# A scan layer with a routed feed-forward: the last batch in two halves of the time axis, and its output stage on centred weights

**Profile.** How to read it: one execution, slowest core, us unless ns; L and a number is a source line. 1 busy time by engine, 2 the same in 40 slices (tenths; PEclk the granted TensorE clock), 3 DMA queues, 4 the chain that set the end, 5 groups by cost and what they waited for, 6 DMA issues and landing times.

```text
span 492.9 us, 3255 instructions
## 1 busy us (share of the span) xinstructions
PE 306.6 (62%) x934; PEld 159.9 (32%) x934; DVE 356.5 (72%) x357; ACT 170.2 (35%) x197; POOL 312.3 (63%) x244
## 2 busy tenths in 40 slices
PE   0742496747789784487975546966614678848700
PEld 0320232212435331433442132522314435636600
DVE  4039999999999999959999999999733302443630
ACT  1524647723447730623881221341001003313200
POOL 7026776693798874899887489894661240563753
PEclk9956599987589967568996657899755598987955
DMA  6994989974668872666975268872010046000000
GB/s 125 135 167 155 318 274 293 294 254 133 241 197 305 258 253 85 171 218 217 303 247 204 85 186 309 275 235 101 5 37 0 6 102 151 8 14 8 21 5 1
DMA packets 36093, 78.79 MB, mean 160 GB/s; under 512 B 11955, under 2 KB 17930, under 8 KB 36076
## 3 DMA queue, kind: packets, MB, share of 16 engines
q1 hardware_dynamic: 32796, 72.91, 46.8%
q0 software_dynamic: 3280, 5.69, 5.6%
HBM read 72.38 MB, written 7.71 MB: 162 GB/s over the span
## 4 chain that ended last, share of the span: by engine, by line
DVE 47%; POOL 13%; issue 12%; PE 11%; DMA 4%; another core or an unknown queue 3%; SPq 3%; DVEq 2%; ACT 2%; POOLq 1%; ACTq 0%
DVE h L935 25%; DVE Bp L927 11%; POOL prod L395 5%; POOL slots L450 4%; PE M L859 3%; DMA xs_in<-in_x_dram 3%; PE Cp L848 3%; SPq L280 2%; PE Yp L848 2%; DVE Cp L919 2%; DVEq L910 2%; DVE oh L999 1%; DVE delta L917 1%; DVE lrev L994 1%
## 5 line engine op out<-in xcount | busy, mean ns | idle before, releaser
L395 POOL TENSOR_TENSOR prod<-h,csb 128x1024 f32<-128x1024 f32 x64 | 151.4, 2374 | 58.3 <-DVE h L935 37.3
L744 PE MATMUL Yp<-prod,ident 128*128 128x512 f32 x256 | 152.9, 735 | 39.3 <-POOL prod L395 39.3
L935 DVE TENSOR_TENSOR_SCAN h<-dA,Bp 128x1024 f32<-128x1024 f32 x64 | 146.1, 2283 | 3.9 <-DVE Bp L927 0.4
L588 ACT ACTIVATE dA<-delta,aneg 128x1024 f32<-128x1024 f32 x64 | 72.2, 1143 | 113.9 <-DVE delta L917 55.8
L744 PEld LDWEIGHTS Yp<-prod,ident 128*128 128x128 f32 x256 | 54.6, 229 | 111.7 <-issue 59.3
L927 DVE TENSOR_TENSOR Bp<-Cp,bsb 128x1024 f32<-128x1024 f32 x64 | 78.9, 1232 | 2.2
L1102 DVE TENSOR_TENSOR dA<-M,b2s 128x320 f32<-128x320 f32 x8 | 3.9, 491 | 57.4 <-PE M L859 43.6
L450 POOL DMA_INDIRECT slots<-rows,slot x32 | 33.3, 1042 | 13.2 <-issue 12.9
L485 POOL DMA_INDIRECT out_dram<-dA,h x20 | 19.8, 992 | 29.5 <-DVE dA L1116 24.3
L598 ACT ACTIVATE bT<-M 65x512 f32<-65x512 f32 x16 | 9.4, 590 | 61.5 <-PE M L766 61.5
L753 PE MATMUL M<-woT,yt 128*128 128x64 f32 x64 | 13.3, 393 | 19.4 <-DVE yt L960 19.4
(11 more groups left out here) (225 smaller groups left out, 484.1 us busy)
## 6 DMA issues: line engine op xcount, KB each, us to landing
bsb<-bc_rows SPq DMA_DIRECT2D x64, 512.0 KB, 5.3
csb<-bc_rows SPq DMA_DIRECT2D x64, 512.0 KB, 5.3
slots<-fill POOLq DMA_DIRECT2D x1, 2620.0 KB
h<-slots SPq DMA_DIRECT2D x4, 327.5 KB, 4.7
out_dram<-rows POOLq DMA_DIRECT2D x4, 256.0 KB, 3.3
csb<-slots SPq DMA_DIRECT2D x3, 327.5 KB, 6.0
xs_in<-in_x_dram SPq DMA_DIRECT2D x1, 768.0 KB, 13.6
w1s<-in_L_ffn_w_dram SPq DMA_DIRECT2D x1, 512.0 KB
```

Of the source, the lines that this page charges most:

```text
L395: po.tensor_tensor(prod[:, k % 4, :], h[:, k % 3, :], csb[:, k % CSLOTS, :], ALU.mult).then_inc(s_pP, 1)
L588: ac.activation(dA[:, n % 3, :], delta[:, :], ACT.Exp, scale=aneg[:, n:n + 1]).then_inc(s_dA, 1)
L744: ins = te_.matmul(Yp[:, HB[q]], idn, prod[:, (16 * s + n) % 4, HB[q]], start=(n == 0), stop=(n == 15), skip_group_check=True)
L935: ve.tensor_tensor_scan(h[:, k % 3, :], dA[:, n % 3, :], Bp[:, :], 0.0, ALU.mult, ALU.add).then_inc(s_scan, 1)
```

**Old kernel.**

| what | value |
|---|---|
| time, median of 3 runs | 492.48 us (lowest 492.29) |
| profiled execution, its own time / its span | 494.67 us / 492.9 us |
| busy: PE / PEld | 306.6 us (62%) / 159.9 us (32%) |
| busy: DVE | 356.5 us (72%) |
| busy: ACT | 170.2 us (35%) |
| busy: POOL | 312.3 us (63%) |
| mean granted TensorE clock, share of full speed | 0.775 |
| chain that ended last: DVE / POOL / issue / PE | 47% / 13% / 12% / 11% |

**Task.**

```python
xn = LN(LN_c(x), ln_g, ln_b)                      # per token, over 64 channels
xi, z = split(xn @ in_proj_w.T)                   # 128 inner channels each
u = silu(causal_conv4(xi) + conv_b)
dt, Bm, Cm = split(u @ x_proj_w.T)
delta = softplus(dt @ dt_proj_w.T + dt_proj_b)
for n in range(16):                               # 16 states, each a scan over 1024 steps
    h[n] = scan(exp(delta * A[:, n]) * h + delta * u * Bm[n])
y = sum_n(h[n] * Cm[n]) + u * D
y = (y * silu(z)) @ out_proj_w.T + skip_scale * xn
x1 = x + (LN(y) * ln_g + ln_b) @ proj_w.T + proj_b
t = LN(x1); logits = t @ gate_w + gate_b          # 8 experts, top 1, capacity 640
out = x1 + prob * (relu(t_e @ w1[e] + b1[e]) @ w2[e] + b2[e])   # kept tokens only
```

**Modification.** The work is cut into five units in place of four batches: batches 0 to 2 whole, and batch 3 as two units of 512 steps each. ACT copies the last column of each state of the first half into a small tile, from which the scans of the second half start. The back is rebuilt: D*u enters the PSUM sum as a matmul with a diagonal matrix, the skip as a matmul into the output projection's PSUM, and the weights are centred (multiplied by I - 1/64) so that no mean has to be subtracted; squares are taken by ACT, DVE sums them, and ACT takes the inverse root as exp(-0.5 * ln). The second norm and the gate share one matmul of 72 columns, and the gate's bias is added afterwards. The last unit's back has its multiplies on DVE, and the separate functions for the last batch are gone.

```diff
-R_ONE, R_RES, R_PRB, R_ID, ROW = C, C + 1, 2 * C + 1, 2 * C + 2, 2 * C + 3
+R_RES, R_PRB, R_ID, ROW = C, 2 * C, 2 * C + 1, 2 * C + 2
+UNITS = [(b, 0, T) for b in range(B - 1)] + [(B - 1, 0, T // 2), (B - 1, T // 2, T // 2)]
+V = len(UNITS)
+CARRY = V - 2
...
+            def back(v, n):
+                b, t0, nt = UNITS[v]
+                if n == 4 and not last(v):
+                    pool.wait_ge(b_y2, v + 1)
+                    pool.wait_ge(b_rs, v + 1)
+                    po.tensor_tensor(n2[:, 0:nt, 0:C], y2[:, 0:nt, :], over(bs[:, 2, 0:nt], C), ALU.mult).then_inc(b_n2, 1)
+                if n == 14 and not last(v):
+                    pool.wait_ge(b_cg, quads(v + 1))
+                    pool.wait_ge(b_rs3, v + 1)
+                    po.tensor_tensor(lgm[:, 0:nt, :], cg[:, 0:nt, C:CG_W], over(bs[:, 12, 0:nt], E), ALU.mult)
+                    pool.drain()
+                    po.tensor_tensor(lgb[:, 0:nt, :], lgm[:, 0:nt, :], gb[:, :].unsqueeze(1).broadcast_to([P, nt, E]),
+                                     ALU.add).then_inc(b_lgb, 1)
+                    po.tensor_tensor(rows[:, 0:nt, 0:C], cg[:, 0:nt, 0:C], over(bs[:, 12, 0:nt], C),
+                                     ALU.mult).then_inc(b_h3, 1)
...
+            def decay(v, n):
+                k, c = N * v + n, span(v)
+                if k >= 3:
+                    act.wait_ge(s_scan, k - 2)
+                ac.activation(dA[:, k % 3, c], delta[:, c], ACT.Exp, scale=aneg[:, n:n + 1]).then_inc(s_dA, 1)
+
+            def carry(n):
+                k = N * CARRY + n
+                act.wait_ge(s_scan, k + 1)
+                ac.activation(hl[:, n:n + 1], h[:, k % 3, HALF - 1:HALF], ACT.Copy).then_inc(s_hl, 1)
+
+            def inverse_root(o, nt):
+                ac.activation(bs[:, o + 1, 0:nt], bs[:, o, 0:nt], ACT.Ln, scale=1.0 / C, bias=eps5[:, 0:1])
+                act.drain()
+                return ac.activation(bs[:, o + 2, 0:nt], bs[:, o + 1, 0:nt], ACT.Exp, scale=-0.5)
+
+            def back(v, n):
+                nt = UNITS[v][2]
+                if n == 2:
+                    act.wait_ge(b_op, v + 1)
+                    ac.activation(sq[:, 0:nt, :], tiles(M0[:, 0:nt * C], C, nt), ACT.Square).then_inc(b_sq, 1)
+                    if not last(v):
+                        ac.activation(y2[:, 0:nt, :], tiles(M0[:, 0:nt * C], C, nt), ACT.Copy).then_inc(b_y2, 1)
+                if n == 3:
+                    act.wait_ge(b_var, v + 1)
+                    inverse_root(0, nt).then_inc(b_rs, 1)
+                if n in (5, 6) and n - 5 < nt // 4:
+                    q = n - 5
+                    act.wait_ge(b_tr, quads(v) + q + 1)
+                    ac.activation(bT[:, HB[q]], M1[0:C + 1, :], ACT.Copy).then_inc(b_n2T, 1)
+                if n in (8, 9) and n - 8 < nt // 4:
+                    q = n - 8
+                    act.wait_ge(b_tr3, quads(v) + q + 1)
+                    ac.activation(bT[0:C, HB[q]], M1[0:C, :], ACT.Copy).then_inc(b_h3T, 1)
+                if n in (10, 11) and n - 10 < nt // 4:
+                    q = n - 10
+                    act.wait_ge(b_lg, quads(v) + q + 1)
+                    src = tiles(M1[:, 0:4 * CG_W], CG_W, 4)
+                    ac.activation(sq[:, 4 * q:4 * q + 4, :], src[:, :, 0:C], ACT.Square)
+                    ac.activation(cg[:, 4 * q:4 * q + 4, :], src, ACT.Copy).then_inc(b_cg, 1)
+                if n == 13:
+                    act.wait_ge(b_var3, v + 1)
+                    inverse_root(10, nt).then_inc(b_rs3, 1)
+                if n == 15:
+                    act.wait_ge(b_ld, v + 1)
+                    ac.activation(lex[:, 0:nt, :], ld[:, 0:nt, :], ACT.Exp).then_inc(b_ex, 1)
...
+            def add_state(v, n):
+                k, b = N * v + n, UNITS[v][0]
+                if n == 0:
+                    pe.wait_ge(b_yg, v)
+                    pe.wait_ge(f_silu, b + 1)
+                    for q in halves(v):
+                        te_.matmul(Yp[:, HB[q]], diagD[:, :], at_half(u, b, q), start=True, stop=False,
+                                   skip_group_check=True)
+                pe.wait_ge(s_pP, k + 1)
+                for q in halves(v):
+                    ins = te_.matmul(Yp[:, HB[q]], idn, prod[:, k % 4, HB[q]], start=False, stop=(n == 15),
+                                     skip_group_check=True)
                 ins.then_inc(s_sum, 1)
...
+                    pe.wait_ge(b_yg, v + 1)
+                    for t in range(nt):
+                        tok = slice((t0 + t) * P, (t0 + t + 1) * P)
+                        te_.matmul(M0[:, t * C:(t + 1) * C], yt[:, tok], woT[:, :], start=True, stop=False)
+                        ins = te_.matmul(M0[:, t * C:(t + 1) * C], xnT[0:C, b % 3, 3 + tok.start:3 + tok.stop], sk[:, :],
+                                         start=False, stop=True)
                     ins.then_inc(b_op, 1)
...
+                if n in (10, 11) and n - 10 < nq:
+                    q = n - 10
+                    pe.wait_ge(b_h3T, quads(v + 1))
+                    if q == 1:
+                        pe.wait_ge(b_cg, quads(v) + 1)
+                    for t in range(4):
+                        ins = te_.matmul(M1[:, t * CG_W:(t + 1) * CG_W], bT[0:C, (4 * q + t) * P:(4 * q + t + 1) * P],
+                                         cgw[:, :], start=True, stop=True)
+                    ins.then_inc(b_lg, 1)
...
-            def normed_tiles(f):
-                dve.wait_ge(n_z, 1 if first(f) else 2)
-                ve.tensor_copy(zt[:, :, 0:C], at_tiles(fz, f)).then_inc(f_z, 1)
...
+                if N * CARRY <= k - 3 < N * (CARRY + 1):
+                    dve.wait_ge(s_hl, k - 3 - N * CARRY + 1)
+                if v == CARRY + 1:
+                    dve.wait_ge(s_hl, n + 1)
                 dve.wait_ge(s_mul, k + 1)
                 dve.wait_ge(s_dA, k + 1)
+                ve.tensor_tensor_scan(h[:, k % 3, c], dA[:, k % 3, c], Bp[:, c],
+                                      hl[:, n:n + 1] if v == CARRY + 1 else 0.0, ALU.mult, ALU.add).then_inc(s_scan, 1)
...
-            def last_norm(k, src, dst, done):
-
-                link, o = Chain(dve, l_dve, k, 4), 10 * k
-                link(ve.tensor_scalar(bs[:, o + 1, :], bs[:, o, :], 1.0 / C, None, ALU.mult))
-                link(ve.tensor_tensor(bxm[:, :, :], src, over(bs[:, o + 1, :], C), ALU.subtract))
-                link(ve.tensor_tensor(dst, bxm[:, :, :], bxm[:, :, :], ALU.mult))
-                link(ve.reduce_sum(bs[:, o + 2, :], dst, X))
-                link.end()
-                ve.tensor_scalar(bs[:, o + 4, :], bs[:, o + 2, :], 1.0 / C, LN_EPS, ALU.mult, ALU.add).then_inc(l_var, 1)
-                dve.wait_ge(l_rstd, k + 1)
-                ve.tensor_tensor(dst, bxm[:, :, :], over(bs[:, o + 5, :], C), ALU.mult).then_inc(done, 1)
...
+                b, t0, nt = UNITS[v]
+                c = span(v)
                 if n == 0:
 
-                    dve.wait_ge(s_sum, 16 * g + 16)
-                    ve.scalar_tensor_tensor(yt[:, :], at(u, g), Dcol[:, :], Yp[:, :], ALU.mult,
-                                            ALU.add).then_inc(b_yt, 1)
-                    dve.wait_ge(b_yt, g + 1)
-                    dve.wait_ge(f_gate, g + 1)
-                    ve.tensor_tensor(yt[:, :], yt[:, :], at(sz, g), ALU.mult).then_inc(b_yg, 1)
+                    dve.wait_ge(s_sum, 16 * v + 16)
+                    dve.wait_ge(f_gate, b + 1)
+                    ve.tensor_tensor(yt[:, c], Yp[:, c], sz[:, b % 2, c], ALU.mult).then_inc(b_yg, 1)
                 if n == 2:
-                    dve.wait_ge(b_op, g + 1)
-                    dve.wait_ge(f_skx, g + 1)
-                    ve.tensor_tensor(y2[:, :, :], tiles(M0[:, :], C), at_tiles(skx, g), ALU.add).then_inc(b_y2, 1)
-                    dve.wait_ge(b_y2, g + 1)
-                    ve.reduce_sum(bs[:, 0, :], y2[:, :, :], X).then_inc(b_sum, 1)
-                    if last(g):
-                        dve.wait_ge(b_sum, g + 1)
-                        last_norm(0, y2[:, :, :], n2[:, :, 0:C], b_n2)
-                if not last(g) and n in (3, 8):
-                    k = n // 8
-                    dve.wait_ge((b_sq, b_sq3)[k], g + 1)
-                    ve.reduce_sum(bs[:, 10 * k + 2, :], (n2, rows)[k][:, :, 0:C], X).then_inc((b_var, b_var3)[k], 1)
+                    dve.wait_ge(b_sq, v + 1)
+                    ve.reduce_sum(bs[:, 0, 0:nt], sq[:, 0:nt, :], X).then_inc(b_var, 1)
+                if n == 3 and last(v):
+                    dve.wait_ge(b_rs, v + 1)
+                    ve.tensor_tensor(n2[:, 0:nt, 0:C], tiles(M0[:, 0:nt * C], C, nt), over(bs[:, 2, 0:nt], C),
+                                     ALU.mult).then_inc(b_n2, 1)
                 if n == 7:
-                    dve.wait_ge(b_pr, g + 1)
-                    dve.wait_ge(b_sent, 16 + SENT * g)
-                    if not first(g):
-                        dve.wait_ge(b_res, 16 * g)
-                    t1 = rows[:, :, R_RES:R_RES + C]
```

(204 more changed lines are left out.)

316 lines of the change are left out of this document (104 added, 212 removed).

**Forecast.** The prediction took DVE to set the pace while batches are scanned, with the last back running alone behind the last product. Its sum was 492.5 - 9 - 20 + 7, about 471 us, rounded to 472 us, range 461 to 486 us.

**Effect.**

| | before | after |
|---|---|---|
| time, median of 10 runs each | 492.4 us | 500.06 us |
| span of the profiled execution | 492.9 us | 498.4 us |

The account below looks back on a forecast made before the run.

Parts of the forecast that it names:

- The two middle batches: Batches 1 and 2: 3.3 us per back off DVE plus some waits, 4 to 5 us each, so 9 us less.
- the last batch's scans: Batch 3's scans in two halves: batch 2's back and scatter must pass within a half unit, so 7 us more.
- the stretch behind the scans: From last product to load of experts' rows: only half a batch's back left, 31 us for 51.4, so 20 us less.
- its share for the inverse roots: Part of the 20 us less at the end: no inverse root behind POOL's queue, where an 11.4 us scatter came first.
- The strongest way to the other side: Last batch: back stalls both halves, 46 us each for 34; scans grow 24 us, tail gives 12; about 496 us.

**Why the prediction was wrong.**

The prediction was 472 us with a range of 461 to 486 us, a chance of 0.15 for a change within 2% and of 0.07 for slower by more; measured were 500.06 us, 1.6% slower than before.

Two terms of its sum failed. The two middle batches were to win 9 us and lost 4.9 us, which is 14 us off; the last batch's scans were to grow by 7 us and grew by 26.3 us, which is 19 us off. The third, the stretch behind the scans, came as forecast, and 5.8 us less in the experts, which were not in the sum, hid part of the miss.

**The main cause.** The skip was moved onto TensorE as one matmul per tile inside the output projection, in the chain from the gated y to the squares that VectorE waits for. There a 64-row matmul now alternates with a 128-row one, and for a whole batch the stage took 9.9 us in place of 3.6 us, at the same granted clock of 0.50. With only these matmuls left out the kernel took 477.4 us, 2.4% faster than the kernel before on the same chip (489.5 us) instead of 1.6% slower: they cost 4% of the time, about 20 us. Over half of it is the change of rows: with the skip padded to 128 rows, the same number of matmuls in the same order, one started every 0.43 us instead of every 0.62 us and the kernel took 489.1 us, 0.6% faster than before (492.6 us there), so that the alternation costs 2.2%, about 11 us. Most of the rest is the place: issued as a group ahead of the wait for the gated y, the skip let the kernel reach 483.7 us, 2.0% faster than before (492.6 us), though as written that kernel leaves part of the skip out of the sum.

The Trainium skill says in "TensorEngine Tiling (Array Packing)", section "Key Properties", that changing the tiling mode, not just the tile, drains TensorE. The trace agrees as far as it can: 0.19 us more for each matmul that has other rows than the one before it, at the lower clock. That going from 64 to 128 rows is such a change of mode, and that the time is a drain, no row shows.

**The middle batches, forecast 9 us less: the step that failed.** The prediction counted 3.3 us per back taken off VectorE and some waits, 4 to 5 us in each of two batches, and gave nothing for the work that came onto TensorE in the same chain. The work did leave VectorE, whose busy time in these two batches fell by 10.2 us, but its waits there rose from 5.9 to 20.7 us, and the two batches took 167.1 us in place of 162.2 us. Without the skip's matmuls they took 154.0 us, 8.2 us less than before: the skip took 13.1 us. That 8.2 us comes near the forecast of 9 is partly luck. More work left VectorE than the 3.3 us per back that were counted, and the waits that were to shrink rose from 5.9 us even without the skip, to as much as 8.2 us, of which 6.9 us are for GpSimd's logits.

**The stretch behind the scans, forecast 20 us less: right.** From the end of the last scan to the load of the experts' rows it fell from 53.8 to 33.0 us; from the end of the last product, as the forecast counts, from 51.4 to 31.6 us. It was the halving that won this: with the halves and the old back the stretch took 34.7 us, and with the rebuilt back on whole batches 54.0 us, though its inverse roots no longer wait behind GpSimd's scatter. So the forecast's size was right, and its share for the inverse roots did not show: the rebuilt back of a whole batch is as long as the old one with that wait in it. About 6 us of those 54.0 are the skip's longer stage, an estimate from 9.9 us against 3.6 us.

**The last batch's scans, forecast 7 us more: the other step that failed, they took 26.3 us more.** 48.9 us went to the first half and 42.9 us to the second. The prediction let a half unit's scans take about 30 us, which is half of the whole batch's, and gave nothing for what does not halve. A scan and a drive multiply do not halve with the tile: the scan took 1.21 to 1.28 us at 512 steps against 2.29 at 1024, the multiply 0.70 against 1.23, and a gap of 0.20 us stood before most half scans. Timeline of VectorE in the kernel after, one state in 2.2 us:

```profile
361.86 1.28 DVE L934 TENSOR_TENSOR_SCAN h<-dA,hl,Bp 128x512 f32<-128x512 f32 x1 [0.20 <-ACT dA L562]
363.17 0.70 DVE L922 TENSOR_TENSOR Bp<-Cp,bsb 128x512 f32<-128x512 f32 x1
364.07 1.28 DVE L934 TENSOR_TENSOR_SCAN h<-dA,hl,Bp 128x512 f32<-128x512 f32 x1 [0.20 <-ACT dA L562]
```

and before, one state of twice the length in 3.64 us:

```profile
74.98 2.29 DVE L935 TENSOR_TENSOR_SCAN h<-dA,Bp 128x1024 f32<-128x1024 f32 x1
77.30 1.23 DVE L927 TENSOR_TENSOR Bp<-Cp,bsb 128x1024 f32<-128x1024 f32 x1
```

Sixteen states at 2.15 us and sixteen at 2.22 us are 69.9 us, against 58.2 us for sixteen at 3.64 us: 11.7 us of the 26.3, and the gaps are over half of that (0.40 of 0.73 us for each whole state). The other 14.6 us are what is left: about 11 us of longer waits, 8.1 us for the squares and 3.9 us for GpSimd's product against 1.0 us of waits in all before, and the rest work of the two backs. The largest single wait stands in the first half, where VectorE waited for the squares of a whole batch behind 9.9 us of output projection and skip:

```profile
300.93 0.69 DVE L949 TENSOR_REDUCE bs<-sq 128x8 f32<-128x512 f32 x1 [6.75 <-ACT sq L578]
```

Without the skip's matmuls that wait is gone and the scans still took 88.8 us, since the wait for GpSimd's product rose from 3.9 to 8.6 us. So the skip is not what made the scans long.

The halves alone, with the old back, made the kernel 2.7% slower, so they do not pay for themselves; but taking only the halves back leaves it 0.8% slower than before, and taking only the skip's matmuls away makes it 2.4% faster. That is why the skip, not the halving, is named the main cause of the sign. Of the forecast's miss of 28 us it explains about 20. With the skip left out, 0.9762 of 492.4 us would be about 481 us, inside the range, but in part by luck: the scans are still 16 us over their forecast there, and the experts took 11.0 us less than before.

**The strongest way to the other side** was named as both halves stalling at about 46 us each, with 496 us as its end. The halves did take 48.9 and 42.9 us, near that figure, and the stretch behind them won 20 us rather than the 12 us named there. What it missed is that the middle batches would lose their gain too.

**Not in the sum.** The experts, whose code did not change, took 86.9 us before and 81.1 us after. Without that the kernel after would stand another 5.8 us behind in the profiled executions.

**What to carry to other kernels.**

Work that leaves the busiest engine for another one is only free if it does not stand in a chain that the busiest engine waits for; issue it ahead of the wait when its inputs are there early. Let short matmuls in one sequence have the same number of rows: padding with zero rows was cheaper here than alternating 64 and 128. Before cutting a unit in two, take the fixed part of each instruction from its time at both sizes, add the gap before it, and count the length of the other batch's chain that must pass in the shorter slots.

**What the runs showed of the hardware.**

A float32 matmul of 128x64 (two passes) took 0.43 to 0.46 us in sequence at a granted clock of 0.50 to 0.51, whether it had 64 or 128 rows, as long as its neighbours had the same; alternating between 64 and 128 rows, it took 0.62 us.

The expert stage, the same code in every kernel here, took between 75.9 and 86.9 us in the eight profiled executions: 86.9 us at a granted clock of 0.77 before, 81.1 us at 0.81 after and 75.9 us at 0.83 with the skip left out. In these three the order follows the clock, but not in all eight: with the skip ahead of the wait it took 83.4 us at 0.82, and with the skip padded to 128 rows 79.5 us at 0.80. The executions are from more than one chip, and the cause stays open.
